# Storing expert rows in fours that end with block 65 instead of block 68

**Profile.** How to read it: one execution, slowest core, us unless ns; L and a number is a source line. 1 busy time by engine, 2 the same in 40 slices (tenths; PEclk the granted TensorE clock), 3 DMA queues, 4 the chain that set the end, 5 groups by cost and what they waited for, 6 DMA issues and landing times.

```text
span 443.9 us, 7672 instructions
## 1 busy us (share of the span) xinstructions
PE 392.4 (88%) x2048; PEld 271.9 (61%) x2048; DVE 238.5 (54%) x1110; ACT 131.7 (30%) x338; POOL 125.7 (28%) x134
## 2 busy tenths in 40 slices
PE   3999999999999999999999755999999999999200
PEld 1444544545545444454687633999999999999200
DVE  5862364373472663633867865454554554786422
ACT  1011201312012112011122220556656656656100
POOL 2000000006742060150335313000000057777773
PEclk9999999999999999999999956899999999999755
DMA  8999999999998788897812992599999999976432
GB/s 317 402 395 425 429 425 426 427 427 425 425 375 310 278 317 289 283 325 285 288 50 61 390 379 96 179 346 367 365 391 390 384 386 386 400 237 194 123 96 60
DMA packets 51500, 139.30 MB, mean 314 GB/s; under 512 B 6929, under 2 KB 15634, under 8 KB 42258
## 3 DMA queue, kind: packets, MB, share of 16 engines
q1 hardware_dynamic: 42770, 122.21, 72.9%
q0 software_dynamic: 4096, 8.40, 6.1%
q10 hardware_dynamic: 4608, 8.39, 5.2%
HBM read 115.90 MB, written 23.07 MB: 313 GB/s over the span
## 4 chain that ended last, share of the span: by engine, by line
PE 80%; DVE 9%; POOL 4%; issue 3%; DMA 2%; POOLq 0%; ACT 0%; SPq 0%; DVEq 0%
PE acc L694 37%; PE bank L812 12%; PE bank L822 12%; PE acc L702 7%; POOL adj_sb L335 4%; PE bank L805 3%; PE acc L777 3%; PE bank L723 2%; PE bank L711 2%; DMA adj_sb<-adj_t 1%; PE acc L737 1%; PE bank L717 1%; DVE x_sb L622 1%; PE bank L731 1%; DVE x_sb L676 1%
## 5 line engine op out<-in xcount | busy, mean ns | idle before, releaser
L694 PE MATMUL acc<-adj_sb,z_sb 128*128 128x512 f32 x384 | 169.7, 594 | 0.0
L325 POOL DMA_INDIRECT dispatched_rows<-rows_sb,slot_of x64 | 62.9, 983 | 206.5 <-DMA dispatched_rows<-zeros 98.5
L694 PEld LDWEIGHTS acc<-adj_sb,z_sb 128*128 128x128 f32 x384 | 71.1, 190 | 80.4 <-issue 80.4
L335 POOL DMA_INDIRECT adj_sb<-expert_rows,slot_of x64 | 60.5, 946 | 105.6 <-DMA expert_rows<-z_sb 89.8
L666 DVE COPY z_sb<-bank 128x128 f32<-128x128 f32 x128 | 37.2, 291 | 54.7 <-PE bank L822 54.6
L403 ACT ACTIVATE hid_t<-bank,adj_sb 128x128 f32<-128x128 f32 x120 | 37.6, 364 | 23.7 <-PE bank L812 23.4
L644 DVE COPY xb_t<-bank 128x128 f32<-128x128 f32 x128 | 36.0, 282 | 4.3 <-PE bank L805 3.7
L822 PE MATMUL bank<-adj_sb,hid_t 128*128 128x128 f32 x240 | 37.0, 276 | 0.0
L812 PE MATMUL bank<-xb_t,adj_sb 128*128 128x128 f32 x240 | 36.8, 276 | 0.1
L805 PE MATMUL bank<-cst,xb 128*128 128x128 f32 x128 | 35.2, 277 | 1.0 <-DMA xb<-dispatched_rows 1.0
L403 ACT ACTIVATE hid_t<-bank,wb 128x128 f32<-128x128 f32 x88 | 27.6, 364 | 28.1 <-PE bank L812 27.7
(11 more groups left out here) (123 smaller groups left out, 444.1 us busy)
## 6 DMA issues: line engine op xcount, KB each, us to landing
adj_sb<-adj_t SPq DMA_DIRECT2D x56, 1024.0 KB, 12.0
adj_sb<-w_experts SPq DMA_DIRECT2D x60, 257.0 KB, 5.5
wb<-w_experts SPq DMA_DIRECT2D x44, 257.0 KB, 5.2
dispatched_rows<-zeros SPq DMA_DIRECT2D x8, 1024.0 KB, 20.3
adj_sb<-adj_tail SPq DMA_DIRECT2D x8, 1024.0 KB, 4.8
xb<-dispatched_rows ACTq DMA_DIRECT2D x32, 256.0 KB, 5.7
expert_rows<-z_sb SPq DMA_DIRECT2D x32, 256.0 KB, 5.5
zeros<-w_experts SPq DMA_DIRECT2D x12, 257.0 KB, 6.4
```

Of the source, the lines that this page charges most:

```text
L325: pool.indirect_dma_start(out=rows_dram[:, :], out_offset=bass.IndirectOffsetOnAxis(ap=slot_of[:, k, t:t + 1], axis=0), in_=rows_sb[:, t, ...
L335: pool.indirect_dma_start(out=pairs_sb[:, k, t, :], out_offset=None, in_=y_dram[0:written * QUAD * P, :], in_offset=bass.IndirectOffsetOnA ...
L694: last = pe.matmul(bank_acc[:, :], z_sb[:, c, :], adj_sb[:, s, i, :], start=(c == 0), stop=(c == TILES - 1))
```

**Timings so far.**

| what | before |
|---|---|
| time, median of 3 (lowest to highest) | 445.03 us (443.68 to 447.48) |
| the profiled execution: its time / its span | 445.74 us / 443.9 us |
| mean granted clock of TensorE, as a share of full speed | 0.947 |
| busy: PE / DVE / ACT / POOL | 392.4 / 238.5 / 131.7 / 125.7 us |
| L335, GpSimd's 64 gathers: first and last start | 358.6 and 437.4 us, 940/944/1037 ns each (min/median/max) |
| L335, a gather's DMA to landing, min/median/max | 2.4/2.6/5.5 us |
| L277, the 32 stores of four blocks, DMA to landing, min/median/max | 2.0/5.5/8.9 us |
| 300 to 380 us: PE busy, DMA's busy share, rate | 79.99 of 80 us, 1.04, 377 and 387 GB/s |
| 420 to 444 us: PE, DVE, POOL busy | 0.00, 6.29, 14.08 us |

**Task.**

```python
x = x + _L0_gnn_ref(_layernorm(x), adj, L0_gnn_W, L0_gnn_b)        # adj @ (LN(x) @ W.T + b)
...
logits = xf @ Wr + br                                              # xf = LN(x), 4096 x 128
topk_logits, topk_idx = jax.lax.top_k(logits, TOP_K)               # TOP_K = 2 of E = 64
gates = jax.nn.softmax(topk_logits, axis=1)
combine = jnp.zeros((T, E), xf.dtype).at[jnp.arange(T)[:, None], topk_idx].add(gates)
for e in range(E):
    h = jax.nn.relu(xf @ W1[e] + b1[e])                            # 128 -> 256
    y = h @ W2[e] + b2[e]                                          # 256 -> 128
    out = out + combine[:, e:e + 1] * y
x = x + out
```

**Change tried.** Block n takes position n + 3 (`FIRST`) in both DRAM tensors and in the two rings of 16 blocks in SBUF, so the quads hold blocks 0, 1 to 4, 5 to 8, ..., 61 to 64, ..., 125 to 127 with one position unused: 33 quads instead of 32. The bound `DONE_AT` is one block lower (65 for the first tile, before 66), so the quad that the first tile waits for is complete with its 65th block, before with its 68th. The waits, the ring positions and the slot arithmetic follow; the last quad has a store of its own, and both tensors grow from 128 to 132 blocks, which adds a ninth store of zeros (of 256 KB) to the eight of 1 MB ahead of the dispatch. SyncE issues a quad's store after the weight load of its first turn position (`m % QUAD == 0`), before after that of its last.

```diff
--- before.py
+++ after.py
@@ -41,7 +41,9 @@
 QUADS = YRING // QUAD
 WB_SLOTS = 11
 LOOKUP = 8
-ROWS = BLOCKS * P
+FIRST = QUAD - 1
+LOADS = -(-(FIRST + BLOCKS) // QUAD)
+ROWS = LOADS * QUAD * P
 WCOLS = HID + HID // P * D + HID // P
 C_ID, C_TRI, C_IOTA, C_BLK = 0, P, 2 * P, 2 * P + E
 C_COLS = C_BLK + 1
@@ -50,8 +52,8 @@
 LATE = OUTS - 2 * PAIRS
 
 
-DONE_AT = [E + K * (t + 1) for t in range(TILES)]
-assert DONE_AT[-1] == BLOCKS
+DONE_AT = [E - 1 + K * (t + 1) for t in range(TILES)]
+assert DONE_AT[-1] == BLOCKS - 1 and (FIRST + DONE_AT[0]) % QUAD == 0
 
 
 BIAS_AT = (1, 4, 5, 9, 11)
@@ -236,7 +238,9 @@
             sp.wait_ge(b2_zeroed, 1)
             for half in range(2):
                 sp.dma_start(b2_sb[half * E:(half + 1) * E, half, :], b2).then_inc(router_w_in, 16)
-            rows_z = rows_dram.ap().rearrange("(z p r) c -> z p (r c)", p=P, r=16)
+            ZEROED = N * K // (16 * P) + E // 16
+            rows_z = rows_dram[0:ZEROED * 16 * P, :].rearrange("(z p r) c -> z p (r c)", p=P, r=16)
+            rows_end = rows_dram[ZEROED * 16 * P:ROWS, :].rearrange("(p r) c -> p (r c)", p=P)
 
             def load_chunk(j, zero_part):
                 for s in range(SLOTS):
@@ -250,6 +254,8 @@
                                 sp.wait_ge(zeros_set, 1)
 
                             sp.dma_start(rows_z[z], zeros[:, :]).then_inc(rows_zeroed, 16)
+                        else:
+                            sp.dma_start(rows_end, zeros[:, 0:(ROWS // P - 16 * ZEROED) * D]).then_inc(rows_zeroed, 16)
 
             for j in range(1, 4):
                 load_chunk(j, j - 1)
@@ -273,7 +279,7 @@
             def store_y(i, q):
 
                 load = RINGS * QUADS * i + q
-                sp.wait_ge(y_ready, QUAD * (load + 1))
+                sp.wait_ge(y_ready, QUAD * (load + 1) - FIRST)
                 sp.dma_start(yv[bass.ds(load, 1), :, :, :].rearrange("o p u c -> p (o u) c"),
                              y_sb[:, q % QUADS * QUAD:(q % QUADS + 1) * QUAD, :]).then_inc(y_out[q % QUADS], 16)
 
@@ -291,11 +297,11 @@
                         sp.wait_ge(y_done, n - TURN + 1)
                     sp.dma_start(weights(m, 0, WCOLS), w_experts[bass.ds(experts[m % LOOKUP], 1), :, :].rearrange(
                         "o p c -> p (o c)")).then_inc(wb_in[m], 16)
-                    if m % QUAD == QUAD - 1 and (not isinstance(n, int) or n >= TURN):
+                    if m % QUAD == 0 and (not isinstance(n, int) or n >= TURN):
                         store_y(i - 1, m // QUAD)
 
             sp.wait_ge(experts_known, 1)
-            sp.wait_ge(rows_zeroed, 16 * 8)
+            sp.wait_ge(rows_zeroed, 16 * 9)
             sp.wait_ge(adj_used, SLOTS * WHOLE + SLOTS // 2)
             load_turn(0)
             sp.wait_ge(experts_known, 2)
@@ -306,6 +312,9 @@
                 store_y(TURNS - 1, q)
                 if (BLOCKS - TURN) // QUAD + q in STORE_AFTER:
                     store(*STORE_AFTER[(BLOCKS - TURN) // QUAD + q])
+            sp.wait_ge(y_ready, BLOCKS)
+            sp.dma_start(yv[bass.ds(LOADS - 1, 1), :, :, :].rearrange("o p u c -> p (o u) c"),
+                         y_sb[:, 0:QUAD, :]).then_inc(y_out[0], 16)
             for t, tiles in STORES[len(STORE_AFTER):]:
                 store(t, tiles)
             sp.wait_ge(stored, 16 * len(STORES))
@@ -315,7 +324,7 @@
             pool.memset(b2_sb[:, :, :], 0.0).then_inc(b2_zeroed, 1)
             pool.memset(zeros[:, :], 0.0).then_inc(zeros_set, 1)
 
-            pool.wait_ge(rows_zeroed, 16 * 8)
+            pool.wait_ge(rows_zeroed, 16 * 9)
             for j in range(CHUNKS):
                 pool.wait_ge(slots_ready, j + 1)
                 pool.wait_ge(rows_copied, j + 1)
@@ -328,7 +337,7 @@
 
 
             for t in range(TILES):
-                written = -(-DONE_AT[t] // QUAD)
+                written = -(-(FIRST + DONE_AT[t]) // QUAD)
                 for s in range(QUADS):
                     pool.wait_ge(y_out[s], 16 * (written // QUADS + (s < written % QUADS)))
                 for k in range(K):
@@ -390,10 +399,10 @@
                     n = TURN * i + m
 
                     q = m // QUAD
-                    if m % QUAD == 3 and (not last or q + AHEAD < RINGS * QUADS):
+                    if m % QUAD == 0 and (not last or q + AHEAD <= RINGS * QUADS):
                         load = RINGS * QUADS * i + q + AHEAD
                         if not isinstance(load, int) or load >= QUADS:
-                            act.wait_ge(xbt_done, QUAD * (load - QUADS + 1))
+                            act.wait_ge(xbt_done, QUAD * (load - QUADS + 1) - FIRST)
                         load_rows(load, (q + AHEAD) % QUADS)
                     act.wait_ge(wb_in[m], 16 * (i + 1))
                     act.wait_ge(hid_done, n + 1)
@@ -452,8 +461,9 @@
                                       ALU.subtract, ALU.mult).then_inc(z_ready, 1)
 
             def small_work():
-                for t in (count, room, shift, zero_e, expert_of, given, left, base):
+                for t in (count, room, shift, zero_e, expert_of, left, base):
                     dve.memset(t[:, :], 0.0)
+                dve.memset(given[:, :], float(FIRST * P))
                 dve.memset(ones[:, :], 1.0)
 
             def from_consts():
@@ -582,7 +592,7 @@
                 after()
                 dve.tensor_scalar(slot_p[:, :, qs], slot_i[:, :, qs], P - 1, 2, ALU.bitwise_and, ALU.logical_shift_left)
                 rstep(dve.tensor_scalar(slot_u[:, :, qs], slot_i[:, :, qs], 7, QUAD - 1, ALU.logical_shift_right, ALU.bitwise_and))
-                rstep(dve.tensor_scalar(slot_i[:, :, qs], slot_i[:, :, qs], ROWS - QUAD * P, None, ALU.bitwise_and))
+                rstep(dve.tensor_scalar(slot_i[:, :, qs], slot_i[:, :, qs], (1 << 15) - QUAD * P, None, ALU.bitwise_and))
                 after()
                 rstep(dve.tensor_tensor(slot_p[:, :, qs], slot_p[:, :, qs], slot_u[:, :, qs], ALU.bitwise_or))
                 after()
@@ -658,9 +668,9 @@
                     if m in (BIAS_AT[4], BIAS_AT[4] + 1):
                         dve.wait_ge(bias_done, PAIRS + i + 1)
                         add_bias(2 * PAIRS + i, m - BIAS_AT[4], bias_banks[0])
-                    y = m % YRING
-                    ring = RINGS * i + m // YRING
-                    if m % QUAD == 0 and (not isinstance(ring, int) or ring >= 1):
+                    y = (m + FIRST) % YRING
+                    ring = RINGS * i + (m + FIRST) // YRING
+                    if y % QUAD == 0 and (not isinstance(ring, int) or ring >= 1):
                         dve.wait_ge(y_out[y // QUAD], 16 * ring)
                     dve.wait_ge(y_done, n + 1)
                     dve.tensor_copy(y_sb[:, y, :], bank[4 + m % 2][:, 0:D]).then_inc(y_ready, 1)
@@ -799,10 +809,10 @@
 
             def turn_block(i, m):
                 n = TURN * i + m
-                q = m % YRING // QUAD
-                if m % QUAD == 0:
-                    pe.wait_ge(xb_in[q], 16 * (RINGS * i + m // YRING + 1))
-                pe.transpose(bank[m % 2][:, 0:P], xb[:, q, m % QUAD, 0:D], ident).then_inc(xbt_done, 1)
+                y = (m + FIRST) % YRING
+                if y % QUAD == 0 or (isinstance(n, int) and n == 0):
+                    pe.wait_ge(xb_in[y // QUAD], 16 * (RINGS * i + (m + FIRST) // YRING + 1))
+                pe.transpose(bank[m % 2][:, 0:P], xb[:, y // QUAD, y % QUAD, 0:D], ident).then_inc(xbt_done, 1)
 
             def first_layer(i, m):
                 n = TURN * i + m
@@ -878,7 +888,7 @@
     consts[:, C_ID:C_ID + P] = np.eye(P)
     consts[:, C_TRI:C_TRI + P] = np.triu(np.ones((P, P)), 1)
     consts[:, C_IOTA:C_IOTA + E] = np.arange(E)
-    consts[:, C_BLK] = np.arange(P) * P
+    consts[:, C_BLK] = (FIRST + np.arange(P)) * P
     ins = {
         "x": x, "adj_t": adj_t, "adj_tail": adj_tail, "w_t": np.asarray(L0_gnn_W).T, "w_last": np.asarray(L0_gnn_W)[:, D - 1], "b": L0_gnn_b, "w_router": L0_ffn_Wr,
         "b_router": L0_ffn_br, "w_experts": np.concatenate([w1, w2, b1], axis=2), "b2": L0_ffn_b2, "consts": consts,
```

**Effect.** The kernel needs nearly the same time, 0.38% less.

| | before | with the change |
|---|---|---|
| time, median (lowest to highest) | 445.99 us (443.68 to 448.82), 22 runs | 443.61 us (442.01 to 446.95), 22 runs |
| ratio, 95% interval | | 0.9962 (0.9944 to 0.9979) |
| the profiled execution: its time / its span | 445.74 / 443.9 us | 445.49 / 443.6 us |

The change makes the kernel faster by 0.38%, which is 0.0038 x 445.99 = 1.7 us (0.9 to 2.5 us by the interval). The two medians lie 2.4 us apart; the text goes by the ratio and its interval. The profiled execution of the changed kernel was one of its slower ones, 1.9 us above the median, so the two spans in the table differ by only 0.3 us. A second execution of each kernel was traced for that reason.

The account below looks back on a forecast made before the run. The prediction took GpSimd's fixed-pitch train of gathers to bound the kernel from the first gather on. It summed 445.0 - 1.3 (earlier train) + 0.1 (zeros) = 443.8 us, range 442.4 to 445.8.

Parts of the forecast that it names:

- The train sets the end: GpSimd's gathers, issued every 1.25 us from 358.61 to 437.41 us, bound the kernel, so the end follows their start.
- Tile 1's quad, and not the first one, sets the train: Tile 1 waits for the next quad, stored at about 352.57 us, and starts at 359.90, so 2.94 us shrink to 1.26.
- The first store's issue: On SyncE, the store of the quad complete with block 64 is issued 2.94 us earlier, at 348.34 instead of 351.28 us.
- The delay from a store's issue to the gather behind it: From a quad's store to the gather waiting for it: 7.33 us, taken for both tile 0 and tile 1.
- The later quads do not stop the train: Later tiles need a quad every 5.0 us and quads come every 4.23 us, so the gathers do not stop again.
- The ninth store of zeros: Added store of zeros while DMA is busy: may cost some tenths, entered in the sum as 0.1 us.
- The other side that I named: Second store lands 3 us later among weight loads, tile 1 starts 1.7 us later, zeros cost 0.5 us: 447.2 us.

**Why the prediction was right.**

I forecast 443.8 us, 1.2 us below before, by one chain: GpSimd's 64 gathers, two for each output tile, run as a train of fixed pitch that sets the end; the quad (four blocks stored at once) that its first gather waits for is stored 2.94 us earlier, and 1.26 us of that are left once the second tile, tile 1, has waited for its own quad. Measured were 443.61 us and a ratio of 0.9962 (0.9944 to 0.9979), which is 1.7 us (0.9 to 2.5). The forecast ratio, 1 - 1.2 / 445.0 = 0.9973, lies in that interval. That the two times agree within 0.2 us is partly luck: I subtracted from the median of three runs, 445.03 us, and over 22 runs the kernel before takes 445.99 us, from which the same 1.2 us would have given 444.8.

The main cause of the gain is that tile 1's first gather, and behind it the 61 others at a fixed pitch, start earlier, because tile 0's two gathers are now out of their way. Before, both tiles waited for the store of blocks 64 to 67, issued at 351.28 us, and tile 1 stood 361.16 - 358.61 = 2.55 us behind tile 0's start. Now tile 0 goes with the store that ends with block 64, and tile 1 starts when its own quad has landed. That quad ends with block 68, one block later than before, and its store is issued 1.29 us later, so with equal delays 2.55 - 1.29 = 1.26 us are gained. In two traces of each kernel tile 1's first gather starts at 361.16 and 362.47 us before, and at 360.52 and 359.55 us with the change, 1.78 us earlier in the mean.

- **The train sets the end: right.** Of the eight traces of all kernels, each ends 6.4 to 6.5 us after the last gather's start, so the span follows the start of the last gather. With the new numbering kept and only the old bound (66 blocks stored before tile 0 may start, instead of 65) put back, both tiles waited for the quad that ends with block 68 and the kernel took 446.51 us, 1.0034 (1.0009 to 1.0059) of the time before.
- **Tile 1's quad, and not the first one, sets the train: right, and the key step.** The gap between tile 0's and tile 1's gathers was forecast at 359.90 - (355.67 + 2 x 1.25) = 1.7 us; the traces show idle times of 2.19 and 1.77 us, of which 0.30 us stand between any two gathers. Holding back tile 1's gathers alone by one quad left the first gather early (353.96 us) and made the kernel slower than before, 448.0 us, 1.0042 (1.0009 to 1.0075). Whoever takes the first gather's 2.5 to 4.4 us for the gain overstates it by a factor of about two.
- **The first store's issue: half a microsecond off in one trace of two.** I took it at 348.34 us, 0.51 us behind block 64's copy; it came at 348.81 and 348.51 us, 0.97 and 0.52 us behind that copy (347.84 and 347.99). A weight load stands just ahead of such a store on SyncE in both kernels; in the first trace of the change it took 0.79 us, from 347.97, where it took 0.33 us in the second and ahead of the store of before. It cost nothing, since tile 0 is not what the train waits for.
- **The delay from a store's issue to the gather behind it: mis-sized as a constant.** I used 7.33 us for both stores, from one trace. The changed kernel shows 7.29 and 7.95 us in one trace, and 7.02 and 6.82 us in the other, and the kernel before 7.82 us in its second. Each tenth of the one ahead of tile 1 goes into the time. It explains only a part of why tile 1 came out 1.78 us earlier and not 1.26. The 361.16 us that I subtracted from was an early draw of the kernel before: over two traces its tile 1 starts at 361.82 us in the mean, 0.66 us later, while with the change it starts at 360.04, only 0.14 us later than the 359.90 I forecast, so 1.26 + 0.66 - 0.14 = 1.78 us. Of these added 0.52 us, 0.19 us are the stores' delays and 0.33 us are blocks that ran later in the second trace of before (block 64 copied at 348.65 us instead of 347.83), ahead of anything that the change touches there. Two traces of each kernel cannot tell 1.2 from 1.7 us, and the interval of the ratio holds both.
- **The later quads do not stop the train: right.** After tile 1 no gap over 0.31 us stands in either trace of the change.
- **The ninth store of zeros: 0.1 us expected, none seen.** It is issued at 90.38 us, inside the adjacency stream where DMA is busy throughout, yet TensorE is busy for 40.00 of the 40 us from 80 to 120 with and without it, and block 64 is copied at 347.83 and 348.65 us before and at 347.84 and 347.99 us after. What it did move is GpSimd's writing of the routed rows, which waits for the zeros: it starts at 107.0 us instead of 101.3, and still issues its last row write at 271.1 us (271.3 before), so that delay is made up.

The other side that I named, a second store landing 3 us late, did not happen; the largest excess was 0.6 us.

What is not settled: whether other boundaries of the quads do as well as the change's. With block n at position n + 2 instead of n + 3, both stores come one block later, and ten runs gave a ratio of 0.9996 (0.9974 to 1.0019); yet the trace has delays of only 5.05 and 5.92 us and a last gather as early as the change's (436.07 us). Why its delays are short stays open. With block n at n + 1, where tiles 0 and 1 share the quad that ends with the 67th block, the ratio was 0.9993 (0.9964 to 1.0022), with the last gather at 435.94 us. Ten runs of the change on the same chip gave 0.9961 (0.9932 to 0.9991), which overlaps both, so neither is told from the change by its time.

**What to carry to other kernels.**

When a queue of evenly paced work waits on stages that come in groups, list for each item the group it needs, and take the largest of (group's arrival minus the item's place in the queue times the pitch): that item sets the whole train, and it need not be the first. Here moving the groups' boundaries made the first item 2.5 us or more earlier, but the second lost its place in the same group, and its own wait took about half back. Put side by side the boundary and the bound that it serves: the new boundaries alone, with the bound one block higher, made the kernel slower.

**What the runs showed of the hardware.**

The 256 KB store of a quad, issued among weight loads that keep DMA busy (busy share 1.04 from 340 to 380 us before), is followed by its gather 5.05 to 7.95 us after issue. The same kind of store is landed after 2.32 us where the weight loads have ended (the last is issued at 380.1 us; busy share 0.39 from 404 to 408), in the chain of waits of the kernel before:

```profile
406.31 2.32 DMA expert_rows<-z_sb
408.69 0.94 POOL adj_sb L335
```

The Trainium skill, in "DMA: Bandwidth & Descriptors", section "Anatomy of one DMA — SWDGE (gpsimd) path", fits a DMA by a fixed part of about 2.0 us plus its bytes at 436 GB/s. The estimate by that fit, made for DMAs that GpSimd issues, is 2.0 + 0.6 = 2.6 us for 256 KB; the trace's 2.32 us on a quiet queue is near it, and the 5 to 8 us among the weight loads are two to three times as much. So most of the wait is neither that fixed part nor the bytes. That the other traffic makes it is the likely reading, but no run takes the weight loads away, so it is not shown, and neither is why the delay differs by over 1 us between executions of one kernel.

From GpSimd's own side the pitch of the gathers hardly moves. From tile 1's first gather to the last it was 1.250 us before, (437.41 - 361.16) / 61, and 1.255 us after, (437.10 - 360.52) / 61. Those five thousandths are 0.33 us over 61 gathers, as much as half of what tile 1 had gained in that trace, and they come mostly from single gathers that took 1.00 to 1.05 us instead of 0.94.
